# A Mamba-2 block on eight cores: causal mask on B·C instead of on the exponents, an own load for group 0's halo, and another order of calls

### Which function is being tuned?

```python
x = L0_attn_hidden_states
xn = _layernorm(x, axis=-1)
x = x + mamba2(xn, W_in, conv_w, ...) + tanh(xn @ f1 @ f2 @ f3 + bias)

# inside mamba2 (_L0_attn_ref)
z, xBC, dt = jnp.split(hidden_states @ W_in, [D_INNER, D_INNER + CONV_DIM], axis=-1)
dt = softplus(dt + dt_bias)
xBC = silu(_causal_conv(xBC, conv_w, conv_b))      # 4 taps: token t needs t-3..t
x, B, C = split(xBC)
a = -exp(A_log)
L = _segsum_exp(dt * a)          # L[l, s] = exp(sum of dt*a over s+1..l) for l >= s, else 0
Y_diag = einsum('bcln,bcsn,bhcls,bcshp->bclhp', C, B, L, X)
Y_off  = einsum('bcln,bchpn,bhcl->bclhp', C, prev, exp(A_cum))
y = (Y_diag + Y_off + x * D) * silu(z)
# rms norm, output projection, residual, layer norm
```

### What does the change do?

1. The mask of the upper triangle leaves the exponents. `exponents` has one product instead of two, the exponents are no longer masked, and `decay` takes their absolute value and then exp(-|x|), two passes of ScalarE. The mask is put on B·C: a new `causal` on GpSimd sets the upper triangle of `btg` to zero, and `weigh` waits for it. The tables `never` and `ident_b` go.
2. The four tokens next to group 0 get a load of their own, and are normalized and transposed along with group 0, so that its convolution waits for no halo from group 1. The second transposed half of group 0 goes to `zf_bank` instead of `yd_bank`.
3. `load(3)` is issued ahead of the loads of the three branch matrices instead of behind them.
4. Four calls of `warm` instead of six. (Three products of blanks each.)
5. The calls are in another order on TensorE, VectorE, ScalarE and GpSimd, over the whole kernel. Of these lists only the beginning is shown.

```diff
+            def causal(b):
+                pool.wait_ge(bg_read, b + 1)
+                g.affine_select(out=btg[:, b % 2, P:2 * P], in_=btg[:, b % 2, P:2 * P], compare_op=ALU.is_ge, fill=0.0, base=0,
+                                pattern=[[1, P]], channel_multiplier=-1).then_inc(causal_done, 1)
...
             def weigh(b, half):
                 dve.wait_ge(e_done, 2 * b + half + 1)
-                dve.wait_ge(bg_read, b + 1)
+                dve.wait_ge(causal_done, b + 1)
...
             def decay(b, half):
                 act.wait_ge(e_in_psum, 2 * b + half + 1)
-                s.activation(tok1[:, :], tok1[:, :], ACT.Exp).then_inc(e_done, 1)
+                s.activation(tok1[:, :], tok1[:, :], ACT.Abs).then_inc(size_done, 1)
+                act.wait_ge(size_done, 2 * b + half + 1)
+                s.activation(tok1[:, :], tok1[:, :], ACT.Exp, scale=-1.0).then_inc(e_done, 1)
...
             def exponents(b, half):
-                mul(tok1[:, :], ident_b[:, :], never[:, :, :].rearrange("p j t -> p (j t)"), start=True, stop=False)
-                mul(tok1[:, :], left[:, 2 * j + half], right[:, :, :].rearrange("p j t -> p (j t)"), start=False, stop=True)\
+                mul(tok1[:, :], left[:, 2 * j + half], right[:, :, :].rearrange("p j t -> p (j t)"), start=True, stop=True)\
                     .then_inc(e_in_psum, 1)
...
             def decay_tables():
-                v.tensor_copy(ident_b[:, :], ident[:, :]).then_inc(tables, 1)
-                v.tensor_scalar(never[:, :, :], upto[:, :].unsqueeze(1).to_broadcast([P, GH, P]), -1.0, -NEVER, ALU.add, ALU.mult)\
-                    .then_inc(tables, 1)
...
             def xt_bank(k, kd):
-                return yd_bank if k < GROUPS - 1 else zf_bank
+                return zf_bank if k == GROUPS - 1 or (k == 0 and kd) else yd_bank
+            def turned(k):
+                w = blocks_of(k) * P
+                return (0, LEAD + w) if k == 0 else (LEAD, w)
...
                 if k == 0:
+                    sp.dma_start(lead_in, x[first_block(0) * P - LEAD:first_block(0) * P, :]).then_inc(lead_loaded, 16)
                     for j in range(n):
                         sp.dma_start(xin[:, 0, j], x_t[:, first_block(0) + j, :]).then_inc(x_first[j], 16)
...
             def transpose_x(k, kd):
+                skip = 0
+                if k == 0:
+                    skip = LEAD
+                    tr(bank[:, 0:LEAD], lead_n[:, kd * P:(kd + 1) * P], ident[0:LEAD, 0:LEAD])
...
             def conv_project(k, ct):
                 pe.wait_ge(xl_done, KD * (k + 1))
-                pe.wait_ge(halo_done, k + 1)
+                if k:
+                    pe.wait_ge(halo_done, k)
```

The first calls on TensorE:

```diff
+            warm(0)
             transpose_x(0, 0)
+            transpose_x(0, 1)
             warm(2)
-            warm(0)
-            warm(4)
-            transpose_x(0, 1)
-            f_inner()
-            warm(5)
+            conv_project(0, 4)
+            conv_project(0, 0)
             transpose_x(1, 0)
-            f_outer()
+            conv_project(0, 1)
             dt_project(0)
             transpose_x(1, 1)
+            conv_project(0, 2)
+            transpose_x(2, 0)
+            dt_project(1)
+            conv_project(0, 3)
+            dt_tokens(0)
+            f_inner()
+            f_outer()
+            transpose_x(2, 1)
             warm(3)
-            transpose_x(2, 0)
-            conv_project(0, 4)
-            conv_project(0, 0)
-            transpose_x(2, 1)
-            dt_project(1)
-            conv_project(0, 1)
-            dt_tokens(0)
-            conv_project(0, 2)
-            conv_project(0, 3)
```

More of the change, by code:

```diff
@@ L52 @@
 LOG_TERMS = 5
-NEVER = -2.0 ** 100
 SOFT = 15
@@ L96, in unit, with normed @@
     return k // 2
+def normed(k):
+    return blocks_of(k) + (k == 0)
 def slots(q):
@@ L329, in _ @@
             load(2)
+            load(3)
             for s_, f_ in ((f1s, f1t), (f2s, f2t), (f3s, f3)):
                 sp.dma_start(s_, f_.rearrange("(k p) n -> p k n", p=P)).then_inc(l_f, 16)
-            load(3)
             load_weights(WZ, DI, l_z)
@@ L675, in _ @@
             norm_shift(3)
[L676 to L680, removed]
+            decay_tables()
             dt_sum(0)
@@ L705, in _ @@
             run_on(0, 4)
+            dt_sum(1)
+            dt_biased(1)
             run_on(0, 3)
             run_on(0, 2)
+            norm_shift(6)
+            halo(3)
+            softplus_den(1)
             run_on(0, 1)
             run_on(0, 0)
-            dt_sum(1)
             weights_end(0)
-            dt_biased(1)
             weigh_front(0, 0)
-            softplus_den(1)
-            norm_variance(6)
+            dt_relu(1)
             weigh_front(0, 1)
-            norm_scale(6)
-            halo(3)
-            dt_relu(1)
             weigh_front(0, 2)
+            weigh_front(1, 0)
+            norm_variance(7)
+            norm_scale(7)
+            halo(4)
             series_start(1)
-            norm_shift(6)
             series_square(1)
@@ L733, in _ @@
             dt_end(1)
-            norm_variance(7)
+            decay_exponents(1)
             valid_dt(1)
[L736 to L739, removed]
+            out_weights()
+            z_low()
+            c_low()
             combine(1)
+            halo(5)
             run_on(1, 5)
             run_on(1, 4)
-            norm_shift(7)
+            norm_variance(8)
+            norm_scale(8)
+            weigh_front(1, 2)
+            dt_sum(2)
+            dt_biased(2)
             run_on(1, 3)
@@ L817, in _ @@
             run_on(3, 3)
-            add_bias(8)
             run_on(3, 2)
+            norm_variance(10)
             run_on(3, 1)
-            dt_sum(4)
+            norm_scale(10)
+            norm_shift(10)
+            weigh_front(5, 2)
             run_on(3, 0)
-            dt_biased(4)
-            dt_relu(4)
+            halo(9)
             weights_end(3)
@@ L827, in _ @@
             weigh_front(6, 1)
+            dt_sum(4)
+            dt_biased(4)
+            weigh_front(6, 2)
+            dt_relu(4)
             softplus_den(4)
@@ L844, in _ @@
             spread_rows(8)
-            skip_x(0)
             combine(4)
             weigh_x(0)
+            causal(0)
             decay_state(0)
+            skip_x(0)
+            causal(1)
+            halo(10)
             add_skip(0)
             weigh_x(1)
+            add_bias(9)
+            weigh_x(2)
             skip_x(1)
+            causal(2)
+            skip_x(2)
+            add_skip(1)
             decay_state(1)
[L853 to L856, removed]
+            add_input(0)
             rms_scale(0)
-            skip_x(2)
-            weigh_x(2)
+            add_bias(10)
             spread_rows(9)
+            causal(3)
             dt_sum(5)
             dt_biased(5)
+            decay_state(2)
+            softplus_den(5)
+            dt_relu(5)
             add_skip(2)
+            last_variance(0)
             weigh_x(3)
-            softplus_den(5)
+            decay_state(3)
+            series_start(5)
+            series_square(5)
             rms_scale(1)
             skip_x(3)
[L868 to L871, removed]
             series_terms(5)
-            add_input(0)
-            add_input(1)
             series_join(5, 0)
-            last_scale(0)
-            decay_state(3)
             series_join(5, 1)
             series_join(5, 2)
+            last_scale(0)
             series_join(5, 3)
@@ L882, in _ @@
             add_skip(3)
+            dt_end(5)
+            valid_dt(5)
+            causal(4)
+            weigh_x(4)
+            decay_state(4)
             rms_scale(2)
[L884 to L887, removed]
+            causal(5)
+            add_input(1)
             decay_exponents(5)
             skip_x(4)
+            combine(5)
+            rms_scale(3)
             add_skip(4)
+            last_variance(1)
+            weigh_x(5)
+            spread_rows(10)
+            last_scale(1)
+            causal(6)
             last_variance(2)
-            last_scale(1)
-            weigh_x(4)
+            skip_x(5)
+            add_input(2)
+            add_skip(5)
             last_scale(2)
[L895 to L902, removed]
             rms_scale(4)
             decay_state(5)
+            decay_state(6)
+            weigh_x(6)
+            causal(7)
+            add_input(3)
+            skip_x(6)
             last_variance(3)
-            combine(5)
-            skip_x(6)
-            weigh_x(6)
             add_skip(6)
             last_variance(4)
+            add_input(4)
+            last_scale(3)
             rms_scale(5)
-            add_input(4)
-            decay_state(6)
-            last_scale(3)
             skip_x(7)
+            add_skip(7)
             last_scale(4)
-            add_skip(7)
+            rms_scale(6)
             add_input(5)
-            rms_scale(6)
             last_variance(5)
@@ L944, in norm_stats @@
```

(217 more changed lines are left out.)

807 lines of the change are left out of this document (370 added, 437 removed).

### Where does the old version spend its time?

One profiled execution on the slowest core, in us unless ns is written; L12 is line 12 of the kernel. 1 busy time (PEld: TensorE's weight loads), 2 busy tenths in 40 slices (PEclk: granted clock), 3 DMA queues, 4 the chain that ended last, 5 costly groups with the idle time before them and its releaser, 6 DMA issues.

```text
span 229.8 us, 4160 instructions; the slowest of 8 cores (226.8 to 229.8 us)
## 1 busy us (share of the span) xinstructions
PE 203.8 (89%) x1183; PEld 169.8 (74%) x1183; DVE 189.7 (83%) x397; ACT 165.5 (72%) x314; POOL 150.5 (65%) x322
## 2 busy tenths in 40 slices
PE   0179868999999999949999999999999999999980
PEld 0136767888888888847898786887888889688880
DVE  1366799999999999997899656967698599998794
ACT  2347958999999998946696979565799933595330
POOL 7324433759957658990656774991477988978754
PEclk9999979999999999976999999999999999999997
DMA  5997730100010100000000000000000000100001
GB/s 104 241 282 190 136 110 1 62 9 0 14 58 8 42 3 0 3 0 0 0 0 1 3 0 1 3 0 1 3 0 0 1 26 0 49 0 1 24 26 68
DMA packets 8618, 8.45 MB, mean 37 GB/s; under 512 B 658, under 2 KB 8340, under 8 KB 8596
## 3 DMA queue, kind: packets, MB, share of 16 engines
q1 hardware_dynamic: 8452, 8.14, 13.2%
q10 hardware_dynamic: 144, 0.05, 0.1%
HBM read 7.14 MB, written 1.05 MB: 36 GB/s over the span
## 4 chain that ended last, share of the span: by engine, by line
PE 72%; DVE 9%; POOL 4%; DMA 4%; issue 4%; ACT 3%; SPq 3%; POOLq 0%; DVEq 0%; ACTq 0%
PE conv L1951 19%; PE zf_bank L1951 12%; PE st_bank L2049 8%; PE yd_bank L2127 5%; PE tok L2032 4%; DMA lay<-in_f_dram 4%; PE tok L1951 3%; PE st_bank L2134 3%; PE small L1980 2%; PE st_bank L2140 2%; DVE u L989 2%; PE yd_bank L1966 2%; PE tok L2117 1%; PE tok L2118 1%; PE tok L2101 1%
## 5 line engine op out<-in xcount | busy, mean ns | idle before, releaser
L989 DVE SCALAR_TENSOR_TENSOR u<-conv,smalls,u 128x384 f32<-128x384 f32 (+1 forms) x135 | 77.6, 589 | 7.6 <-ACT u L1597 6.2
L1951 PE MATMUL conv<-xhl,wh 128*128 128x388 f32 (+1 forms) x180 | 52.1, 373 | 5.2 <-DVE u L989 5.0
L1597 ACT ACTIVATE u<-conv,smalls 128x384 f32<-128x384 f32 (+1 forms) x45 | 29.8, 664 | 15.4 <-PE conv L1951 14.9
L1951 PEld LDWEIGHTS conv<-xhl,wh 128*128 128x128 f32 x180 | 32.6, 198 | 10.5 <-issue 10.2
L563 POOL TENSOR_TENSOR xw<-xr,wts 128x512 f32<-128x512 f32 x24 | 24.9, 1043 | 11.9 <-ACT xr L1618 11.2
L1951 PE MATMUL conv<-xhl,wl 128*128 128x388 f32 (+1 forms) x90 | 30.8, 343 | 0.0
L1610 ACT ACTIVATE xs<-u 128x768 f32<-128x768 f32 (+3 forms) x36 | 25.2, 707 | 1.2 <-DVE u L989 1.0
L989 DVE SCALAR_TENSOR_TENSOR u<-zf_bank,smalls,u 128x384 f32<-128x384 f32 x39 | 23.7, 608 | 1.8 <-ACT u L1597 1.5
L2049 PE MATMUL st_bank<-xw,bt 128*128 128x512 f32 x48 | 24.9, 612 | 0.0
L1966 PE MATMUL yd_bank<-ident,xn 128*128 128x128 f32 x60 | 10.3, 283 | 11.6 <-ACT xn L1530 10.6
L1951 PE MATMUL zf_bank<-wh,xhl 128*128 128x512 f32 (+1 forms) x64 | 19.4, 354 | 0.0
(11 more groups left out here) (196 smaller groups left out, 557.7 us busy)
## 6 DMA issues: line engine op xcount, KB each, us to landing
xin<-in_x_dram SPq DMA_DIRECT2D x9, 384.0 KB, 4.9
out_dram<-obuf SPq DMA_DIRECT2D x8, 128.0 KB, 1.7
lay<-in_w_in_dram SPq DMA_DIRECT2D x2, 256.0 KB, 5.3
lay<-in_w_in_dram SPq DMA_DIRECT2D x1, 512.0 KB, 8.1
mm<-in_w_out_dram SPq DMA_DIRECT2D x1, 512.0 KB, 5.6
xin<-in_x_dram SPq DMA_DIRECT2D x3, 128.0 KB, 2.5
lay<-in_f1t_dram SPq DMA_DIRECT2D x1, 256.0 KB, 7.6
lay<-in_f2t_dram SPq DMA_DIRECT2D x1, 256.0 KB, 7.9
```

Of the source, the lines that this page charges most:

```text
L989: v.scalar_tensor_tensor(out=u[:, ct, 0:w], in0=conv_bank(k, ct)[:, at:at + w], scalar=cw[:, ct, t:t + 1], in1=u[:, ct, 0:w], op0=ALU.mult ...
L1597: s.activation(u[:, ct, 0:w], conv_bank(k, ct)[:, LEAD:LEAD + w], ACT.Identity, bias=cb[:, ct:ct + 1], scale=cw[:, ct, HALO:TAPS]).then_in ...
L1951: last = mul(to, a, c, start=i == 0, stop=i == len(pairs) - 1)
```

### How fast was the old version?

| | |
|---|---|
| time, median of 3 runs | 230.97 us (230.84 to 232.63) |
| the profiled execution | 231.54 us, span of its slowest core 229.8 us |
| spans of the 8 cores | 226.8 to 229.8 us |
| TensorE products busy | 203.8 us (89%) |
| VectorE busy | 189.7 us (83%) |
| ScalarE busy | 165.5 us (72%) |
| GpSimd busy | 150.5 us (65%) |
| DMA | 8.45 MB, mean 37 GB/s |

### Faster or slower?

The edit saved 4.1% of the run time.

| | before | after |
|---|---|---|
| median, four runs each | 230.91 us | 221.77 us |
| range | 230.29 to 232.63 | 221.58 to 221.88 |
| span of the profiled execution's slowest core | 229.8 us | 219.8 us |
| spans of the 8 cores | 226.8 to 229.8 us | 218.3 to 219.8 us |

The ratio is 0.9592, with an interval of 0.9540 to 0.9644: 4.1% less time, 9.1 us. (the earlier trace rows are those of core 3, the slowest before.) One execution of a later run took 248.11 us where the others of its kernel took 222.90 to 224.75 us; it was in a slower state of the chip and stands in no median or ratio.

The account below looks back on a forecast made before the run. The prediction took the start to wait for data in the wrong order and TensorE to have no idle time from 150 to 200 us. Sum: 231.0 - 5 (start) - 3 (mask products) + 1.5 (longer way) = 224.5 us, range 220 to 229.

Parts of the forecast that it names:

- The start brings 5 us: At the kernel's start: own load of four tokens lets the first convolution start at about 16 instead of 25.17 us; 5 us less.
- The mask products off TensorE bring 3 us, and the longer way over ScalarE takes back 1.5 us: Between 150 and 200 us: 16 mask products, 6.2 us, count half, 3 us; longer way from exponents to products costs 1.5 us.
- ScalarE has room for 9.3 us more: Between 150 and 200 us: ScalarE, idle a fifth or more, takes 16 absolute values of 584 ns, 9.3 us, over 70 us.
- The reordered calls behind the start move this by 2 to 3 us either way: Behind the start: the new order of calls can shift the forecast sum by 2 to 3 us either way.
- ScalarE becomes what each block waits for, about 232 us: Rival: each of 16 halves waits half a microsecond for ScalarE, 8 us, giving about 232 us; slower by over 1%: 0.06.

### Why was the prediction right, and where its sum was not?

The time, 221.77 us, lies in the range of 220 to 229 us that was given, and 2.7 us under the likeliest value of 224.5 us. The sum behind that value holds in parts only, and that the time fell inside the range is in part luck: the main source of the gain has no term in it but the 2 to 3 us either way for the reordered calls, and one term, 1.5 us for the mask, measured nothing.

The main cause of the gain is a stall of TensorE in the middle of the kernel that is gone. On core 1 the kernel before, in which TensorE waits there for convolution taps of VectorE, loses 3.05 us of idle time and 1.8 us of clock between 92 and 108 us, and the kernel after nothing (12.95 and 16.00 us busy, clock 0.89 and 1.00). The stall came from six calls on VectorE that build decay tables. They stood between convolution taps for which TensorE's next product waits, and they took 5.7 us instead of 2.5 us because four of them waited for products of GpSimd. With nothing but these calls (and those of the bias) moved to a stretch in which VectorE has time, the kernel before took 224.89 us against 231.56 us. With only the two smallest of them moved ahead by two taps, away from the products, it took 228.26 us against 230.64 us, and the stall was 1.40 us. The kernel after has the calls at 78 to 90 us, where they take 4.6 us and are still in part slow, but TensorE has other work (15.89 of the 16 us from 76 to 92 us busy).

- **"The start brings 5 us."** The mechanism was right: the first convolution hung on the halo from group 1, and with the own load it starts at 14.9 us, where 16 us was expected. It was also right that not all of the 9 us would last. But 5 us isn't what the lead is worth: with the new start put alone into the kernel before, TensorE was 1.7 us ahead at 91 us. That run still took 224.94 us instead of 230.91 us, 6 us less, because the shift moved the table calls out of the way of GpSimd's products and the stall shrank from 3.06 to 0.35 us, with no fall of the clock behind it. With 2.66 us of work that nobody reads put on VectorE in that place the stall was back (2.93 us), and the time 227.98 us, so the start by itself is worth 2.7 us (against 230.64 us). The size came out nearly right for a reason that wasn't in the prediction. Where the 2.7 us come from wasn't tested; the start of the kernel before loses 1.7 us to a low clock from 28 to 36 us (0.79), which the new start keeps at 1.00 on most cores. Within the new order, where the products of the branch's filters no longer fill the gap, undoing the own load cost 4.7 us (226.51 us).
- **"The mask products off TensorE bring 3 us, and the longer way over ScalarE takes back 1.5 us."** This failed. With the mask put back on the exponents the kernel after took 222.03 us, the same time, so the net 1.5 us measured nothing. Half of the products' time, 3 us, was too much already: TensorE was busy for 2.2 us more with them (201.5 against 199.3 us). And what they free was worth nothing to the end; in the kernel after, TensorE has a new wait of 1.0 us for VectorE at 191 us and on core 1 a clock of 0.83 from 190 to 200 us, neither of which it has with the mask's products in place. That a stretch is all busy on TensorE was taken as proof that less work there shortens it. The likely reason, not tested by itself, is that VectorE and GpSimd are close behind in that phase: from 180 to 200 us they were busy for 19.5 and 18.2 of 20 us in the kernel before on this core.
- **"ScalarE has room for 9.3 us more."** Right: it was 11 us busier in all (8.0 us of that goes when the mask is put back), and its second pass waits 0.4 us in sum.
- **"The reordered calls behind the start move this by 2 to 3 us either way."** This is where the missing gain was. It was mis-sized: the order behind the start holds the stall, 4.8 us on core 1, and mending it alone brought 6.7 us. The rows of 36 to 60, 150 to 180 and 180 to 200 us were read, and the two stretches in which TensorE idled and its clock fell, 92 to 108 us and 28 to 36 us, were not.
- **"ScalarE becomes what each block waits for, about 232 us."** Didn't happen: the waits of ScalarE's first pass for the exponents are 5.5 us, against 7.5 us before.

What is open: the kernel before with the new start and the moved tables together took 224.63 us (0.9679 of its baseline), all of the change 221.77 us (0.9592), with intervals that overlap. So 2 to 3 us may belong to the order of the rest, which wasn't run by itself. With the table calls put late in the kernel after, it took 223.73 us, so their place counts for about 2 us there; in that place they met no product of GpSimd, and took 2.4 us.

### What carries over to other kernels?

Where TensorE bounds a kernel, look first for the stretches in which it isn't busy or its clock is under 1.00, and follow its wait back through the engine that released it to the calls that didn't have to stand there. Work on tables and constants belongs where no other engine waits for what stands behind it, and on a path that others wait for, copies or scalings of VectorE between SBUF tiles don't belong beside long products of GpSimd. When two changes together gain little more than each alone, look whether they remove the same stall in different ways.

### What did the runs show of the hardware?

One call of VectorE, `own`, of 128x4 elements, took 1.00 us beside a product of GpSimd, and 0.23 us two taps earlier. `left` took 1.29 us beside one and 0.54 us without, `right` 1.32 and 0.42 us. In the start of before, a scaling of 128x24 elements took 2.29 us beside GpSimd's 2.39 us; in after, with the same call elsewhere, it took 0.18 us. In before that call stood between taps, and TensorE waited 2.01 us for a tap until 31.58 us; whether the call caused that wait wasn't tested. Groups of VectorE, before and then after:

```profile
L978 DVE TENSOR_SCALAR smalls<-smalls 128x24 f32<-128x24 f32 x1 | 2.3, 2290 | 0.0
```

```profile
L1010 DVE TENSOR_SCALAR smalls<-smalls 128x24 f32<-128x24 f32 x1 | 0.2, 181 | 3.0 <-ACT smalls L1527 3.0
```

Such a wait is counted as busy time of VectorE, so no list of waits shows it; it is seen by one group's calls of the same shape having two lengths. The taps, which read one operand from PSUM, took 0.59 to 0.61 us beside the same products. The Trainium skill's page "SBUF — State Buffer", in "Who interferes with whom", says that VectorE's copies, casts and scalar operations in a two-port mode and GpSimd's instructions shut each other out of one shared pair of SBUF ports for a whole instruction, and that an operation with a single SBUF input outside those modes doesn't contend. These rows agree with both.

On core 1 TensorE's clock stayed at 1.00 behind gaps of 1.40 and 1.59 us, and was 0.89 of full over 16 us with gaps of 2.93 and 3.06 us in them. In after, one gap of 1.02 us at 191 us was followed by 0.83 over 10 us. In the run with the new start and the added work on VectorE, all eight cores had the same gap of 2.93 us, and from 92 to 108 us the clock was 0.89 on six of them and 1.00 on the other two. In after, the gap at 191 us was 0.96 to 1.02 us on all cores, and the clock from 190 to 200 us 0.83 on five and 1.00 on three. So the length of a gap alone didn't tell whether the clock falls.
